# x of group 0 in two halves, h and z by halves, and the early means stored without 1/std

**Trace summary.** One profiled execution on the slowest core, in us unless ns is written; L12 is line 12 of the kernel. 1 busy time (PEld: TensorE's weight loads), 2 busy tenths in 40 slices (PEclk: granted clock), 3 DMA queues, 4 the chain that ended last, 5 costly groups with the idle time before them and its releaser, 6 DMA issues.

```text
span 272.4 us, 3890 instructions
## 1 busy us (share of the span) xinstructions
PE 266.2 (98%) x1448; PEld 159.2 (58%) x1448; DVE 233.8 (86%) x385; ACT 172.0 (63%) x139; POOL 44.3 (16%) x101
## 2 busy tenths in 40 slices
PE   8899999999999999999999999999999999999994
PEld 7666667668668844444444444444444444478873
DVE  0788898999779799988779799977979998698996
ACT  3618589975977766665566666665666666575140
POOL 1287556030000101011110000012000000200000
PEclk9999999999999999999999999999999999999998
DMA  6995999977284998999999999999999999992132
GB/s 232 410 416 181 351 352 398 341 255 270 78 310 143 351 355 331 425 410 377 359 324 423 420 410 409 414 377 411 416 417 420 402 408 406 389 395 111 41 116 77
DMA packets 16779, 89.42 MB, mean 328 GB/s; under 512 B 2424, under 2 KB 2936, under 8 KB 8568
## 3 DMA queue, kind: packets, MB, share of 16 engines
q1 hardware_dynamic: 13016, 76.58, 71.8%
q0 software_dynamic: 3744, 12.60, 12.8%
HBM read 84.94 MB, written 4.23 MB: 327 GB/s over the span
## 4 chain that ended last, share of the span: by engine, by line
PE 59%; DVE 18%; DMA 11%; issue 8%; ACT 2%; SPq 1%; POOL 1%; DVEq 0%; POOLq 0%; ACTq 0%
PE bank L1028 38%; PE bank L1007 9%; PE bank L975 6%; PE bank L990 5%; DMA mean_wide<-rows_dram 3%; DMA xs<-x_nat 3%; DMA h_t<-rd_dram 2%; DMA out<-parts 2%; DVE parts L822 2%; DVE parts L815 2%; DVE moments L617 1%; DVE ops L714 1%; DVE mask L720 1%; DVE parts L833 1%; DVE mask L723 1%
## 5 line engine op out<-in xcount | busy, mean ns | idle before, releaser
L1028 PE MATMUL bank<-mask,ops 128*128 128x512 f16 (+1 forms) x896 | 170.9, 352 | 0.0
L543 ACT ACTIVATE mask<-raw,steep_bias 128x2048 f16<-128x2048 int32 x64 | 125.0, 1998 | 47.1 <-PE bank L1028 43.8
L1028 PEld LDWEIGHTS bank<-mask,ops 128*128 128x128 f16 x896 | 87.3, 98 | 82.0 <-issue 0.6
L720 DVE TENSOR_TENSOR mask<-mask 128x1024 f16<-128x1024 f16 x32 | 21.9, 685 | 8.9 <-ACT mask L543 8.9
L740 DVE TENSOR_TENSOR counts<-counts,mask 128x2048 f16<-128x2048 f16 x22 | 26.9, 1224 | 0.7
L1007 PE MATMUL bank<-mask,ops 128*128 128x256 f16 x224 | 25.4, 273 | 0.3 <-DVE mask L723 0.3
L1007 PEld LDWEIGHTS bank<-mask,ops 128*128 128x128 f16 x224 | 21.8, 98 | 5.8 <-issue 2.3
L725 DVE TENSOR_TENSOR mask<-mask 128x1024 f16<-128x1024 f16 x32 | 22.1, 692 | 1.1
L721 DVE TENSOR_TENSOR mask<-mask 128x1024 f16<-128x1024 f16 x32 | 21.9, 683 | 0.0
L723 DVE TENSOR_TENSOR mask<-mask 128x1024 f16<-128x1024 f16 x32 | 21.8, 683 | 0.0
L480 POOL DMA_DIRECT2D out<-parts x12 | 6.6, 546 | 77.8 <-DVE parts L833 77.8
(11 more groups left out here) (127 smaller groups left out, 207.8 us busy)
## 6 DMA issues: line engine op xcount, KB each, us to landing
raw<-adj_t SPq DMA_DIRECT2D x64, 1024.0 KB, 7.7
parts<-x_t POOLq DMA_DIRECT2D x3, 1024.0 KB, 11.4
raw<-x_nat SPq DMA_DIRECT2D x5, 512.0 KB, 8.7
xs<-x_turned SPq DMA_DIRECT2D x5, 512.0 KB, 8.4
out<-parts POOLq DMA_DIRECT2D x8, 256.0 KB, 7.0
xs<-x_nat SPq DMA_DIRECT2D x3, 512.0 KB, 6.8
h_t<-rd_dram POOLq DMA_DIRECT2D x3, 512.0 KB, 8.1
mean_wide<-rows_dram POOLq DMA_DIRECT2D x5, 256.0 KB, 7.5
```

The source lines that it names most:

```text
L543: nc.scalar.activation(mask[:, u % RING, A11:A22 + 1, s * COLS:(s + 1) * COLS], raw[:, step % RAWS, :].rearrange("p (q n) -> p q n", q=4), ...
L720: nc.vector.tensor_tensor(m[:, S1], m[:, A21], m[:, A22], ALU.add).then_inc(s1_ready, 1)
L1028: last = nc.tensor.matmul(product_out(b, p), ops[:, o, t, part, :], mask[:, u % RING, slot, left:left + WIDTHS[b]], start=(t == 0 and part ...
```

**Timings so far.**

| | before |
| --- | --- |
| time, median of 3 | 274.82 us (274.0 to 275.18) |
| profiled execution | 274.19 us, span 272.4 us |
| TensorE (PE) busy | 266.2 us, 98% |
| VectorE (DVE) busy | 233.8 us, 86% |
| ScalarE (ACT) busy | 172.0 us, 63% |
| GpSimd (POOL) busy | 44.3 us, 16% |
| granted TensorE clock | 0.997 |
| transfers, first four slices of 6.8 us | 232, 410, 416, 181 GB/s |

**Computes.**

```python
h = relu(layernorm(x))                        # x: 4096 x 256, over each row, eps 1e-5
mask = (adj > 0)                              # adj: 4096 x 4096, int32 of 0 and 1
agg = mask @ h / max(sum(mask, axis=1), 1)
combined = concat([h @ W_self + b_self, agg @ W_nb + b_nb], axis=1)
out = x + relu(combined @ W_comb + b_comb)
```

**Modification.** The first transfer is one half of x of group 0 (one side of the row blocks); the weights follow, then the second half. VectorE makes the shift of each half by itself (GpSimd did this for the whole group), ScalarE normalises each half, and TensorE transposes the first half, makes its z, transposes the second half, folds W_s and makes the second z. The three filler products are gone. The halves are sorted by side for all groups on the host. On VectorE the scale of the weights comes ahead of the moments of groups 1 and 2. The rows of means of groups 3 and 4 are stored without 1/std of groups 0 and 1; these go with the second store and are spread later, into other rows. The mean of group 3 is added ahead of the moments of groups 6 and 7, and the load of the third mask step is issued behind the second store of rows.

```diff
@@ -27,7 +27,6 @@
 TINY = 1e-30
 STEEP = 32.0
 WARM_UP = 6
-FILL = 3
 
 PAIRS = 16
 GROUPS = 8
@@ -124,7 +123,6 @@
         unscale = stage[:, 3072:3200]
         rescale = stage[:, 3200:3328]
         wn_first = stage[:, 3328:3840].rearrange("p (c n) -> p c n", c=KC)
-        rstd_early = stage[:, 0:1024].rearrange("p (g n) -> p g n", g=UNSCALED)
 
         def raw_half(step, i):
             return raw[:, step, i * 1024:(i + 1) * 1024].bitcast(F32)
@@ -136,7 +134,7 @@
 
         def rstd_place(g):
             if g < UNSCALED:
-                return (0, LATER - LATE + g)
+                return (1, GROUPS - LATE + g)
             return (1, 3 + g - LATE) if g < LATER else (2, g - LATER)
 
         rstd_wide = h_t[:, :, :, :].rearrange("p r c n -> p (r c) n")
@@ -182,13 +180,14 @@
             return h_t[:, g % 2] if g < LATE else xs[:, g, :].rearrange("p (c n) -> p c n", c=KC)
 
         def rstd_slot(g):
-            return (g - LATE + 2) % 4
+            return g if g < UNSCALED else (g - LATE + 2) % 4
 
         def product_out(b, p):
             if b == 0:
                 return bank[p // 2][:, (p % 2) * HALF:(p % 2 + 1) * HALF]
             return bank[(p + 4) % 7][:, 0:WIDTHS[b]]
 
+        x_half_landed = sem("x_half_landed")
         x_landed = [sem(f"x_landed{g}") for g in range(GROUPS)]
         turned_landed = [sem(f"turned_landed{g}") for g in range(GROUPS)]
         late_cleared = sem("late_cleared")
@@ -240,6 +239,9 @@
         unscale_in_psum = sem("unscale_in_psum")
         unscale_col_ready = sem("unscale_col_ready")
         moments_ready = sem("moments_ready")
+        first_moments = sem("first_moments")
+        first_summed = sem("first_summed")
+        shift_first = sem("shift_first")
         chain_summed = sem("chain_summed")
         between_ready = sem("between_ready")
         var_ready = sem("var_ready")
@@ -312,9 +314,10 @@
                     sp.dma_start(rows_dram[i, 0:n, 32 * k:32 * (k + 1)],
                                  rows[32 * k:32 * k + n, i, :]).then_inc(rows_stored[i], 16)
 
+            sp.dma_start(x_rows[0][:, 0:2 * D], x_nat[0, :, 0:2 * D]).then_inc(x_half_landed, 16)
             for c in range(KC):
                 sp.dma_start(near[:, c].rearrange("p k n -> p (k n)"), w_near[c]).then_inc(near_landed[c], 16)
-            load_x(0)
+            sp.dma_start(x_rows[0][:, 2 * D:4 * D], x_nat[0, :, 2 * D:4 * D]).then_inc(x_landed[0], 16)
             sp.dma_start(own_w, w_own).then_inc(own_landed, 16)
             for g in range(1, 6):
                 load_x(g)
@@ -323,13 +326,12 @@
             load_x(6)
             load_x(7)
             load_turned(4)
-            store_rows(0, 16)
+            store_rows(0, 8)
             load_raw(1)
             load_turned(5)
-            sp.wait_ge(moments_ready, 7)
+            load_turned(6)
+            store_rows(1, 28)
             load_raw(2)
-            load_turned(6)
-            store_rows(1, 20)
             load_raw(3)
             load_turned(7)
             for step in range(RAWS, 2 * UNITS):
@@ -345,18 +347,18 @@
         @block.gpsimd
         def _(pool):
             def mean_of(g):
-                pool.wait_ge(moments_ready, g + 1)
+                pool.wait_ge(moments_ready, g)
                 m = moments[:, g]
                 nc.gpsimd.tensor_tensor(shift[:, g, :], m[:, :, 1], m[:, :, 4], ALU.add).then_inc(mean_summed, 1)
 
             def mean_negated(g):
-                pool.wait_ge(mean_summed, g + 1)
+                pool.wait_ge(mean_summed, g)
                 return nc.gpsimd.tensor_scalar(shift[:, g, :], shift[:, g, :], -0.5, None, ALU.mult)
 
             def chain_variance(j):
                 first_g, end_g = CHAINS[j]
                 n = end_g - first_g
-                pool.wait_ge(moments_ready, end_g)
+                pool.wait_ge(moments_ready, end_g - 1)
                 g = slice(first_g, end_g)
                 m = moments[:, g]
                 nc.gpsimd.tensor_tensor(newton_a[:, g], m[:, :, :, 1], m[:, :, :, 4], ALU.subtract)
@@ -410,7 +412,7 @@
             def spread_rstd(i, first_g, n):
                 slot = rstd_slot(first_g)
                 batch, row = rstd_place(first_g)
-                pool.dma_start(rstd_early if first_g < UNSCALED else rstd_wide[:, slot:slot + n, :],
+                pool.dma_start(rstd_wide[:, slot:slot + n, :],
                                rows_dram[batch, 4 * row:4 * (row + n)].rearrange("(o g q) n -> o g (q n)", o=1, q=4)
                                .broadcast_to([P, n, COLS])).then_inc(rstd_landed[i], 16)
 
@@ -426,21 +428,19 @@
             pool.wait_ge(first_zero, 1)
             nc.gpsimd.memset(first[0:1, :], 1.0).then_inc(first_ready, 1)
             pool.wait_ge(half_neg_ready, 1)
-            for g in range(UNSCALED):
-                mean_of(g)
-                mean_negated(g).then_inc(shift_ready, 1)
+            mean_of(1)
+            mean_negated(1).then_inc(shift_ready, 1)
             chain_variance(0)
             chain_pow(0)
             mean_of(2)
             mean_negated(2)
             chain_newton(0)
             shift_by(2)
-            chain_variance(1)
-            chain_pow(1)
             pool.wait_ge(rows_stored[0], 64)
             spread_mean(3)
             spread_mean(4)
-            spread_rstd(3, 0, UNSCALED)
+            chain_variance(1)
+            chain_pow(1)
             chain_newton(1)
             chain_variance(2)
             pool.wait_ge(rows_stored[1], 64)
@@ -449,9 +449,11 @@
             spread_mean(5)
             chain_pow(2)
             spread_mean(6)
+            pool.wait_ge(s_in_psum, 6)
+            spread_rstd(3, 0, UNSCALED)
             chain_newton(2)
             pool.wait_ge(rows_stored[2], 64)
-            pool.wait_ge(s_in_psum, 6)
+            pool.wait_ge(s_scaled, UNSCALED)
             spread_rstd(1, 5, 2)
             spread_mean(7)
             pool.dma_start(bias[:], b_comb).then_inc(b_comb_landed, 16)
@@ -487,9 +489,12 @@
 
         @block.scalar
         def _(act):
-            def normalise(g):
-                act.wait_ge(shift_ready, g + 1)
-                for k in (0, 2, 1, 3):
+            def normalise(g, sides=(0, 1)):
+                if g > 0:
+                    act.wait_ge(shift_ready, g)
+                for k in [2 * side + s for side in sides for s in range(2)]:
+                    if g == 0 and k % 2 == 0:
+                        act.wait_ge(shift_first, k // 2 + 1)
                     nc.scalar.activation(xs[:, g, k * D:(k + 1) * D], xs[:, g, k * D:(k + 1) * D], ACT.Relu,
                                          bias=shift[:, g, k:k + 1],
                                          scale=rstd[:, g, k:k + 1] if g >= UNSCALED else 1.0).then_inc(h_ready, 1)
@@ -512,7 +517,7 @@
                                        ).then_inc(z_ready, 1)
                     else:
                         for s in range(2):
-                            q = 2 * side + s if g >= LATE else 2 * s + side
+                            q = 2 * side + s
                             last = nc.scalar.activation(parts[:, g % 2, o:o + 2, s, :],
                                                         z_bank(g, side)[:, s * D:(s + 1) * D]
                                                         .rearrange("p (h n) -> p h n", h=2), ACT.Identity,
@@ -539,7 +544,6 @@
                 if u == RING - 1:
                     act.wait_ge(wn_ready, 1)
                     act.wait_ge(unscale_col_ready, 1)
-                    act.wait_ge(s_scaled, UNSCALED)
                 nc.scalar.activation(mask[:, u % RING, A11:A22 + 1, s * COLS:(s + 1) * COLS],
                                      raw[:, step % RAWS, :].rearrange("p (q n) -> p q n", q=4), ACT.Sigmoid,
                                      bias=steep_bias[:], scale=2 * STEEP).then_inc(converted, 1)
@@ -552,13 +556,14 @@
 
             act.wait_ge(steep_ready, 1)
             nc.scalar.activation(bias_sum[:, 0:1], steep_bias[:], ACT.Sigmoid)
+            normalise(0, (0,))
             act.wait_ge(wn_folded, 1)
             nc.scalar.activation(abs_wn.rearrange("p c n -> p (c n)"), ps_wn[:, :], ACT.Abs).then_inc(abs_ready, 1)
             nc.scalar.copy(wn_first.rearrange("p c n -> p (c n)"), ps_wn[:, :]).then_inc(wn_first_ready, 1)
-            normalise(0)
+            normalise(0, (1,))
+            normalise(1)
             act.wait_ge(ws_folded, 1)
             nc.scalar.copy(ws.rearrange("p c n -> p (c n)"), ps_ws[:, :]).then_inc(ws_ready, 1)
-            normalise(1)
             take_s(0, 0)
             take_s(0, 1)
             normalise(2)
@@ -617,23 +622,32 @@
                     last = nc.vector.bn_stats(moments[:, g, k, :], x_rows[g][:, k * D:(k + 1) * D])
                 last.then_inc(moments_ready, 1)
 
+            def shift_half(side):
+                dve.wait_ge(x_landed[0] if side else x_half_landed, 16)
+                for k in (2 * side, 2 * side + 1):
```

(64 more changed lines are left out.)

**Estimate beforehand.** TensorE, busy 98% of the span, was taken to set the end; about 0.4 us from the head and perhaps 0.1 us from the means' chain gave about 0.5 us, so 274.3 us, range 273.0 to 275.8 us.

**Outcome.** The kernel now needs 1.9% more time.

The changed kernel took 281.53 us (median of 5 runs, 277.78 to 283.29) against 274.82 us before (274.0 to 275.24): a ratio of 1.0192, 95% interval 1.0131 to 1.0254. It is slower by about 2%, and its runs lie far wider apart than those of before. The slowest of the five runs, more than 1.5% above the fastest, is left out of the ratio; the median holds it.

What follows compares the result with a forecast made beforehand.

Steps and rivals of the forecast that it cites:

- The means' chain: VectorE's sums of means to the adding of group 3's mean: starts perhaps 1.5 us earlier, gives back perhaps 0.1 us.
- The strongest way to the other side: Spread keeps 7.5 us, VectorE waits before moments of groups 6 and 7: about 276.3 us; chance of slower 0.16.
- The head: TensorE's stream from 6.00 to 16.10 us: gains 0.6 us at most, rather 0.4 us.
- fillers and waits taken out: TensorE, 6.00 to 16.10 us: 0.83 us filler products, waits of 0.24 (W_self) and 0.50 us (h copy); 1.57 us.
- later weights: A quarter megabyte of x ahead of the weights, at 410 GB/s, puts the first fold about 0.64 us later.
- new waits: Absolute values and column sums still stand in line behind the first fold: some 0.3 us expected.

**Why the prediction was wrong.**

The forecast was 274.3 us, with a range of 273.0 to 275.8 us; the changed kernel took 281.53 us, 1.92% more than before. The main cause is one transfer that the change moved: 1/std of groups 0 and 1 is spread over the partitions late instead of early. Issued at 43.83 us, it landed at 55.42 us; VectorE, which takes its work in order, waited 4.42 us for it, and TensorE 2.62 us for VectorE in the fastest run. The kernel before with only this part of the change (1/std stored and spread late, with the transfer queue and GpSimd in the changed order) took 279.83 us (1.0207); the changed kernel with the issue of that one transfer moved ahead of GpSimd's power function took 275.97 us (1.0043).

- **The means' chain could only give back TensorE's one stall of 0.27 us behind it, perhaps 0.1 us.** This is the step that failed. It counted what leaves the first store of rows, and not that what left must arrive somewhere: 1/std had been spread at 25.59 us and used at 50.39 us, 24.8 us later. The chain itself came 1.2 us earlier (the means' spread was issued at 23.07 us instead of 24.27 us), near the 1.5 us forecast. In the new order the issue of 1/std stands behind the second store and behind GpSimd's other work, and 7.2 us are left before VectorE asks for it (43.83 to 51.0 us), for a transfer that takes 11.6 to 13.6 us there. This part cost 2.6 us and more, where a gain of 0.1 us was forecast.
- **How much is the late issue, and how much the slow transfer.** Both had to come together: had the transfer taken the 6.2 to 8.3 us of the three of its size in the kernel before, it would have landed by 52.1 us and VectorE would have waited 1.1 us at most (an estimate). The change also loads the third mask step later, and the transfers moved 389 GB/s from 44 to 56 us, against 329 GB/s before. That this made the spread slow is not shown, as no run puts that load back alone.
- **The strongest way to the other side** was that VectorE would wait for the spread of the mean of group 3, now ahead of the moments of groups 6 and 7, for about 276.3 us. VectorE did wait for that mean, 0.53 us, but it was the wrong transfer for the loss: the mean was added 2 us sooner than before. With the late 1/std and the head put right, its new place ahead of the moments cost a wait of 1.19 us, and putting it back took the kernel from 275.3 to 274.48 us (1.0044 to 0.9998 of the kernel before).
- **Nothing in the sum was for the clock.** With the near weights loaded first TensorE stood still for 2.97 us, with the late 1/std alone for 3.55 us. Its granted clock was 0.50 to 0.74 of full speed in the means of the next two stretches of 2 us, which cost 1.7 and 1.5 us more. In the changed kernel the one profiled execution, 277.78 us at a mean clock of 0.998, shows no such fall. Its other runs have mean clocks of 0.987 to 0.994. The missing share times the span, less the 0.55 us of the fastest run, is an estimate of what the clock took there: 1.1 us of the 3.7 us by which the median run's span is longer, and 1.4 to 3.1 us of 1.7 to 5.5 us in the other three. Longer waits may be the rest; no trace of those runs shows it, so why the runs lie so far apart stays open in part.
- **The head was forecast to give 0.4 us, by fillers and waits taken out (1.57 us) less 0.64 us for later weights and 0.3 us of new waits.** It ended 0.94 us later instead. The later weights were mis-sized: the fold of the near weights started at 5.11 us, 1.34 us later than the 3.77 us of before. The 0.64 us came from the 410 GB/s of the profile's second slice, but these bytes travel in the first, and at its 232 GB/s they take 1.1 us (an estimate). The fold also ran at half pace, 3.78 us for eight matmuls that take 1.89 us at full pace, for which the sum had no term. With ten warm-up products ahead of it the fold took 2.16 us, and the product that ends the head (h of group 0 with the folded W_self) started 0.32 us ahead of before, close to the forecast. None of this makes good the loss while the late transfer sets the end: with the head 1.26 us faster the kernel took 279.05 us, with the near weights ahead of x 279.49 us.
- **The forecast time belongs to another kernel.** With ten warm-up products, the spread of 1/std issued sooner and the mean of group 3 added behind the moments again, the kernel took 274.48 us. That is near the forecast of 274.3 us, but not to be told from the kernel before (ratio 0.9998, 0.9976 to 1.002), so no run shows the gain of 0.5 us that the sum promised.

That an early issue hides a transfer is a rule of the Trainium skill too ("DMA: Bandwidth & Descriptors", section "Rules for kernel authors": issue early, compute, wait late). The trace agrees from both ends: no wait with the issue 24.8 us ahead, 4.42 us with 7.2 us.

**What to carry to other kernels.**

When a change takes data out of an early transfer, look for the transfer that now brings them, and compare its new issue with the moment at which the reader asks; here 24.8 us between issue and use became 7.2 us, and as VectorE works through its list in order, the wait passed on to TensorE. Compare it with what such a transfer takes in that stretch (11.6 us here), and not with what it took elsewhere (6.2 to 8.3 us). And a gain at the head of a stream reaches the end only if nothing behind it is pinned to a landing time: a head 1.26 us faster only lengthened TensorE's wait for the late transfer, from 2.62 to 3.57 us.

**What had not been expected of the hardware.**

- The late spread of 1/std, 512 KB issued by GpSimd, took 11.59 to 12.74 us from issue to landing in the four kernels that issue it behind the power function, and 13.40 us in the changed kernel with the issue moved 3.1 us ahead. That brought the landing only 1.3 us forward. In the kernel before, the three spreads of this size took 6.2 to 8.3 us. A spread issued at 38.5 us took 8.3 us in the changed kernel too, as the one issued at 38.4 us did before. Seven loads of 1 MB were issued between 36 and 58 us of the changed kernel, five before; that these made the later spread slow was not tested.
- The rows show a granted clock of 1.00 for the first 9 us of the kernel before and after, while the matmuls of the fold of the near weights lasted 631 ns (median) in the changed kernel and 379 ns with ten warm-up products ahead: the duration points to the lower level where the clock column doesn't. The pace of that fold also changes between profiles with the same head and no gap ahead of it: 2.39 us in the kernel before, and 3.50 us in the kernel before with only the late 1/std. So the gap of 1.14 us ahead of the fold in the changed kernel is not shown to be the whole reason.
